# Eight and eight batches per expert group, the second bias on VectorE, and one register per tile load

**Profile.** How to read it: one execution, slowest core, us unless ns; L and a number is a source line. 1 busy time by engine, 2 the same in 40 slices (tenths; PEclk the granted TensorE clock), 3 DMA queues, 4 the chain that set the end, 5 groups by cost and what they waited for, 6 DMA issues and landing times.

```text
span 815.6 us, 16915 instructions
## 1 busy us (share of the span) xinstructions
PE 700.8 (86%) x5793; PEld 510.9 (63%) x5793; DVE 551.8 (68%) x1253; ACT 428.0 (52%) x798; POOL 473.7 (58%) x616
## 2 busy tenths in 40 slices
PE   3586879999999998988988888999898996999991
PEld 2562546657666575565654657575757785999881
DVE  7563788888888888888888883837444534446643
ACT  1135466575665745646546375666666452555550
POOL 1202155686686776966856653656667675764441
PEclk9675999999999988989989799999999997999996
DMA  4475784847758527346245278533352554677844
GB/s 159 85 197 163 182 210 127 217 134 199 192 175 203 138 78 180 102 104 141 79 86 126 92 240 217 142 113 122 101 174 73 181 177 130 197 200 230 259 124 116
DMA packets 127433, 125.67 MB, mean 154 GB/s; under 512 B 15684, under 2 KB 104668, under 8 KB 127348
## 3 DMA queue, kind: packets, MB, share of 16 engines
q1 hardware_dynamic: 118772, 114.42, 51.6%
q0 software_dynamic: 4992, 8.48, 3.1%
q10 hardware_dynamic: 3584, 1.70, 0.7%
HBM read 77.64 MB, written 48.34 MB: 154 GB/s over the span
## 4 chain that ended last, share of the span: by engine, by line
PE 54%; DVE 18%; SPq 7%; ACT 6%; issue 6%; DMA 6%; ACTq 2%; POOL 1%; DVEq 0%; POOLq 0%
PE small L651 9%; DVE max_a L1134 8%; PE small L582 7%; PE sums L503 6%; PE big L490 4%; PE big L350 4%; PE small L568 3%; PE big L352 3%; PE big L351 3%; PE big L364 3%; PE big L466 2%; ACTq L842 2%; DMA k_stack<-parts_dram 1%; PE small L649 1%; DMA buffer<-y_dram 1%
## 5 line engine op out<-in xcount | busy, mean ns | idle before, releaser
L1134 DVE TENSOR_REDUCE max_a<-big 128x4 f32<-128x1024 f32 x99 | 117.8, 1218 | 44.3 <-PE big L466 44.2
L849 ACT ACTIVATE probs<-big 128x1024 f32<-128x1024 f32 x112 | 108.4, 1031 | 69.4 <-PE big L490 69.1
L1537 POOL TENSOR_TENSOR buffer<-buffer,max_b 128x1024 f32<-128x1024 f32 x32 | 60.8, 1901 | 50.8 <-DVE max_b L1211 50.8
L1580 POOL DMA_INDIRECT xs_dram<-xn,slots x64 | 64.8, 1012 | 32.9 <-DVE slots L1293 18.0
L503 PE MATMUL sums<-probs,v_cols 128*32 128x256 f32 x1024 | 83.4, 399 | 0.4 <-ACT probs L849 0.4
L651 PE MATMUL small<-setup_or_hidden 128*128 128x128 f32 x544 | 79.6, 290 | 0.0
L651 PEld LDWEIGHTS small<-setup_or_hidden 128*128 128x128 f32 x544 | 66.7, 193 | 4.7
L1497 POOL TENSOR_TENSOR rstd_b<-moments_b,eps_col 128x2 f32<-128x2 f32 x32 | 6.3, 195 | 109.0 <-DVE moments_b L1178 108.9
L1590 POOL DMA_INDIRECT y_dram<-key_or_y,places x48 | 48.1, 1002 | 29.6 <-ACT key_or_y L920 13.5
L582 PE MATMUL small<-buffer 128*128 128x128 f32 x512 | 61.2, 278 | 0.0
L1545 POOL TENSOR_TENSOR buffer<-buffer,rec_b 128x1024 f32<-128x1024 f32 x32 | 60.8, 1901 | 0.1
(11 more groups left out here) (278 smaller groups left out, 1908.4 us busy)
## 6 DMA issues: line engine op xcount, KB each, us to landing
fold_gh<-w_dram SPq DMA_DIRECT2D x21, 512.0 KB
setup_or_hidden<-w SPq DMA_DIRECT2D x34, 258.0 KB
buffer<-a_all SPq DMA_DIRECT2D x16, 512.0 KB, 5.8
buffer<-u_all SPq DMA_DIRECT2D x16, 512.0 KB, 3.7
u_all<-buffer SPq DMA_DIRECT2D x30, 256.0 KB, 3.6
parts_dram<-parts SPq DMA_DIRECT2D x32, 192.0 KB, 3.7
q_stack<-parts_dram SPq DMA_DIRECT2D x32, 192.0 KB, 4.5
k_stack<-parts_dram SPq DMA_DIRECT2D x32, 192.0 KB, 5.1
```

What stands on the lines that cost most here:

```text
L849: eng.activation(probs[u % NPROB][:, :, :].rearrange("p h s -> p (h s)"), big.at("key", b, u)[:, :], ACT.Exp, scale=SCALE_A).then_inc(sem[ ...
L1134: eng.tensor_reduce(max_a[:, m, h0:h0 + 4].rearrange("p (a half) -> p half a", half=2), big.at("max", b, u)[:, :].rearrange("p (half a t) ...
L1537: eng.tensor_tensor(s_b[:, m, :, :], s_b[:, m, :, :], max_b[:, m, :].unsqueeze(2).to_broadcast([P, NX, T2]), ALU.subtract).then_inc(sem["s ...
L1580: eng.indirect_dma_start(xs_dram[GROUP_OF[b]], bass.IndirectOffsetOnAxis(ap=slots[:, b, at:at + 1], axis=0), xn3[b % 2][:, m, :], None, bo ...
```

**Old kernel.**

| what | value |
|---|---|
| time, median of 3 runs | 820.22 us (819.9 to 820.6) |
| profiled execution, its own time | 817.52 us |
| span of its profile | 815.6 us |
| TensorE busy | 700.8 us (86%) |
| VectorE busy | 551.8 us (68%) |
| ScalarE busy | 428.0 us (52%) |
| GpSimd busy | 473.7 us (58%) |
| TensorE clock granted, mean | 0.926 |
| DMA over the span | 154 GB/s |

**Task.**

```python
def reference(x, ctx, mask, ...):
    x = x + attn(layernorm(x), W_q, W_k, W_v, W_out)
    x = x + xattn(layernorm(x), ctx, mask, Wq, bq, Wk, bk, Wv, bv, Wo, bo)
    return x + ffn(layernorm(x), w_router, w1, b1, w2, b2)

def ffn(h, w_router, w1, b1, w2, b2):
    values, indices = top_k(h @ w_router.T, 2)
    weights = softmax(values)
    combine = sum(one_hot(indices, 8) * weights[..., None], axis=-2)
    mixed = 0
    for e in range(8):
        h1 = gelu(h @ w1[e].T + b1[e])
        mixed = mixed + combine[:, e] * (h1 @ w2[e].T + b2[e])
    return mixed
```

**Modification.** The groups are eight and eight batches; the count of tiles stays 46. 18 tiles run in iterations 9 to 15, two or three in each, and 28 behind the loop. Fillers end two iterations earlier. The matmuls with b2 are gone: b2 comes as 128 more columns of the w2 load, the same in each partition, and VectorE adds it where it copies the result of the down projection out of PSUM, a copy that ScalarE made before. One register holds expert and place of a tile, and a tile takes three DMAs instead of four. The two expert outputs of a token lie beside each other in DRAM, so that a fetch is one DMA. For the last group GpSimd and ScalarE multiply by the gates and VectorE adds. The order of calls in the loop changes on every engine; TensorE's and VectorE's is shown here.

```diff
-GROUPS = (10, 6)
+GROUPS = (8, 8)
...
-BESIDE = {11: 3, 12: 4, 13: 4, 14: 5, 15: 5}
+BESIDE = {9: 2, 10: 2, 11: 3, 12: 3, 13: 3, 14: 3, 15: 2}
 NW = 4
 NY = 8
-
-WARM = {"turn_x2": {j: 8 for j in range(5, 11)}, "rank": {j: 8 for j in range(0, 5)}, "turn_p": {j: 8 for j in range(0, 11)}}
+W2 = FB * D + D + FB
+
+WARM = {"turn_x2": {j: 8 for j in range(5, 9)}, "rank": {j: 8 for j in range(0, 5)}, "turn_p": {j: 8 for j in range(0, 9)}}
...
-                eng.matmul(ps[:, m * D:(m + 1) * D], ones_b[0:NPIECE, :], b2_of(t), start=True, stop=False)
                 for f in range(FB):
                     last = eng.matmul(ps[:, m * D:(m + 1) * D], hidden[t % 2][:, f, m * P:(m + 1) * P],
-                                      w2_of(t)[:, f * D:(f + 1) * D], start=False, stop=(f == FB - 1))
+                                      w2_of(t)[:, f * D:(f + 1) * D], start=(f == 0), stop=(f == FB - 1))
             last.then_inc(sem["down"], 1)
...
             l, a, bb, d, c = j + 4, j + 2, j + 1, j, j - 1
             t = [tile_at(j, k) for k in range(5)]
+            turn_s(t[0])
             if j == -4:
                 fold(0, fxk, fxq)
                 fold(1, fxk, fxq)
-            times_v(a - 1, 7)
-            max_scores(a, 6)
-            values(a)
-            turn_o(bb)
-            turn_s(t[0])
             turn_s(t[1])
-            max_scores(a, 7)
-            up(t[0])
-            if j == -4:
-                vectors()
-            turn_attn(bb)
             for n in UNITS.get(j, ())[0:1]:
                 key_side(n)
                 value_side(n)
+            turn_attn(bb)
+            up(t[0])
+            turn_x3(d - 1)
+            turn_s(t[2])
+            project(bb)
             if j == -2:
                 for n in range(4):
                     key_side(n)
                     value_side(n)
-            turn_x3(d - 1)
-            project(bb)
-            turn_s(t[2])
+            turn_s(t[3])
+            if j == -4:
+                vectors()
             up(t[1])
             turn_max(a)
-            turn_s(t[3])
             route(c)
+            up(t[2])
             turn_x(l)
+            down(t[0])
             for n in UNITS.get(j, ())[1:2]:
                 key_side(n)
                 value_side(n)
-            up(t[2])
-            down(t[0])
-            warm(bb, "turn_x2")
             rank(c)
+            max_scores(a + 1, 0)
             up(t[3])
+            turn_p(d, 0)
+            down(t[1])
+            warm(bb, "turn_p")
             turn_x2(bb)
-            max_scores(a + 1, 0)
-            warm(bb, "turn_p")
-            down(t[1])
-            turn_p(d, 0)
+            turn_p(d, 1)
+            warm(bb, "rank")
             down(t[2])
-            turn_p(d, 1)
             turn_p(d, 2)
-            warm(bb, "rank")
             turn_p(d, 3)
-            turn_s(t[4])
             cross_scores(bb, 0)
+            key_scores(a, 0)
             down(t[3])
-            key_scores(a, 0)
             qk(l)
             key_scores(a, 1)
             max_scores(a + 1, 1)
             cross_scores(bb, 1)
-            up(t[4])
             key_scores(a, 2)
             max_scores(a + 1, 2)
             cross_out(d)
+            turn_s(t[4])
             max_scores(a + 1, 3)
             times_v(a, 0)
-            down(t[4])
             key_scores(a, 3)
             times_v(a, 1)
+            down(t[4])
             key_scores(a, 4)
+            if j == -4:
+                fold(2, fxv, fxo)
+                fold(3, fxv, fxo)
+                value_bias()
             times_v(a, 2)
             key_scores(a, 5)
             times_v(a, 3)
             key_scores(a, 6)
             times_v(a, 4)
-            if j == -4:
-                fold(2, fxv, fxo)
-                fold(3, fxv, fxo)
-                value_bias()
             key_scores(a, 7)
             times_v(a, 5)
             max_scores(a + 1, 4)
             times_v(a, 6)
             max_scores(a + 1, 5)
+            times_v(a, 7)
+            max_scores(a + 1, 6)
+            values(a + 1)
+            turn_o(bb + 1)
+            max_scores(a + 1, 7)
+            warm(bb + 1, "turn_x2")
+            up(t[4])
...
-        def keep_y(t):
-            if t is None:
-                return
-            ac.wait_ge(*stored(t % NY, t))
-            ac.wait_ge("down", t + 1)
-            eng.activation(y[t % NY][:, :, :].rearrange("p m d -> p (m d)"), small.at("down", t)[:, 0:TN // P * D],
-                           ACT.Copy).then_inc(sem["y"], 1)
+        def weigh_second(b):
+            ac.wait_ge("gate_2", b + 1)
+            ac.wait_ge(f"y_in_{b % 4}", 16 * (b // 4 + 1))
+            for m in range(ST):
+                last = eng.activation(yb[b][:, 1, m, :], yb[b][:, 1, m, :], ACT.Copy, scale=gates[:, b, 1, m:m + 1])
+            last.then_inc(sem["weighed_1"], 1)
...
+        def add_weighed(b):
+            for k in range(2):
+                ve.wait_ge(f"weighed_{k}", b + 1 - FIRST[-1])
+                if k:
+                    ve.wait_ge("combine_0", b + 1)
+                eng.tensor_tensor(x3_all[:, b, :, :], x3_all[:, b, :, :], yb[b][:, k, :, :], ALU.add).then_inc(
+                    sem["combine" if k else "combine_0"], 1)
+
+        def keep_y(t):
+            if t is None:
+                return
+            ve.wait_ge(*loaded_in(t))
+            ve.wait_ge(*stored(t % NY, t))
+            ve.wait_ge("down", t + 1)
+            eng.tensor_tensor(y[t % NY][:, :, :], small.at("down", t)[:, 0:TN].rearrange("p (m d) -> p m d", d=D),
+                              w2_of(t)[:, FB * D:FB * D + D].unsqueeze(1).to_broadcast([P, TN // P, D]),
+                              ALU.add).then_inc(sem["y"], 1)
+
         def combine(b):
             ve.wait_ge("gate_2", b + 1)
-            ve.wait_ge(f"y_in_{b % 4}", 32 * (b // 4 + 1))
+            ve.wait_ge(f"y_in_{b % 4}", 16 * (b // 4 + 1))
...
-            max_keep(a, 6)
             normalise(bb)
+            place_rows(t[0])
             split_s(t[0])
-            place_rows(t[0])
-            max_keep(a, 7)
+            sum_p(d, 1)
             split_s(t[1])
-            if j == 0:
-                split_b2()
-            sum_p(d, 1)
-            split_max(a)
-            place_rows(t[1])
-            residual(bb)
             if j == -4:
                 query_side()
                 split_wqk()
                 spread_biases()
                 keep_fold(0)
                 keep_fold(1)
-            split_s(t[2])
-            invert_sums(d)
             if j == -4:
                 split_ctx()
                 keep_vectors()
-            place_rows(t[2])
+            max_keep(a, 7)
+            split_max(a)
+            invert_sums(d)
+            split_s(t[2])
             split_s(t[3])
+            residual(bb)
             for n in UNITS.get(j, ())[0:1]:
                 value_keep(n)
-            any_keep(bb)
-            place_rows(t[3])
             choose(c)
+            place_rows(t[1])
             if j == -2:
                 for n in range(4):
                     value_keep(n)
             split_xt(l)
-            norm_a(l + 1)
+            place_rows(t[2])
+            any_keep(bb)
+            keep_y(t[0])
             give_slots(c)
+            max_keep(a + 1, 0)
+            keep_y(t[1])
             split_x2(bb)
-            max_keep(a + 1, 0)
             keep_p(d, 1)
             for n in UNITS.get(j, ())[1:2]:
                 value_keep(n)
+            norm_a(l + 1)
+            keep_y(t[2])
+            split_s(t[4])
+            keep_y(t[3])
+            place_rows(t[3])
             keep_p(d, 3)
             masked(d + 1, 0)
+            place_rows(t[4])
             max_keep(a + 1, 1)
-            split_s(t[4])
             rest_qk(l)
+            masked(d + 1, 1)
             max_keep(a + 1, 2)
-            masked(d + 1, 1)
             max_keep(a + 1, 3)
-            place_rows(t[4])
+            if j == -4:
+                keep_fold(2)
+                keep_fold(3)
+                keep_value_bias()
             cross_residual(d)
             sum_p(d + 1, 0)
             max_keep(a + 1, 4)
             max_keep(a + 1, 5)
-            if j == -4:
-                keep_fold(2)
-                keep_fold(3)
-                keep_value_bias()
-        for t in range(sum(BESIDE.values()), len(TILES)):
-            split_s(t)
-            split_late(t)
-            place_rows(t)
+            max_keep(a + 1, 6)
+            keep_y(t[4])
+        split_late(LATE)
+        split_s(LATE)
+        place_rows(LATE)
+        for t in range(LATE, len(TILES)):
+            if t > LATE + 1:
+                keep_y(t - 2)
+            if t + 1 < len(TILES):
+                split_late(t + 1)
+                split_s(t + 1)
+                place_rows(t + 1)
             if t in COMBINED_LATE:
                 combine(COMBINED_LATE[t])
+        keep_y(len(TILES) - 2)
+        keep_y(len(TILES) - 1)
         for b in range(FIRST[-1], NB):
-            combine(b)
```

(142 more changed lines are left out.)

98 lines of the change are left out of this document (39 added, 59 removed).

**Forecast.** TensorE was taken to set the pace behind the loop and, with VectorE nearly as full, mostly in the loop. Loop -18, tiles behind it +4, waits there -4, end +2 make -16: 804 us, range 790 to 820.

**Outcome.** Run time went down by 4.2%.

The changed kernel takes 787.77 us (median of 10 runs, 780.35 to 793.07) and the kernel before 820.76 us (median of 10, 819.48 to 822.99): a ratio of 0.9578, with a 95% interval from 0.9549 to 0.9607. The ratio is that of the means of the runs in the fast state, which leaves out the one at 793.07 us. The profiled execution took 784.23 us with a span of 782.4 us.

What follows compares the result with a forecast made beforehand.

Steps and rivals of the forecast that it cites:

- The price of a bias matmul: Down projections: each three-row b2 matmul takes 0.16 us; dropping two gives about 0.3 us a tile, 14 us over 46 tiles.
- TensorE alone sets the pace behind the loop: Expert tiles behind the attention loop: TensorE sets the pace, two tiles following each other in 4.14 us.
- two waits that it saw in the chain: Behind the loop: two 3.3 us waits for reloaded expert outputs; shorter commands and earlier splitting of the next tile return 4 us.
- Three tiles fewer in the loop: Attention loop: three tiles fewer at 4.14 us each, -12.4 us.
- 32 fillers fewer: Attention loop: 32 filler matmuls fewer at no more than 0.13 us each, -4 us.
- more tiles behind the loop: Behind the loop: 28 tiles at 3.84 us against 25 at 4.14, +4 us.
- its 80%: Attention loop: about 80% of 22 us counted, -18, as VectorE is nearly as full and two iterations newly get tiles.
- The rival of the prediction: Loop: VectorE's new order delays scores' maxima, 1 us in each of 16 iterations; 826 us; chance of slower by over 0.2%: 0.13.
- The end, +2 us: Kernel's end: eight batches instead of six left, multiplications shared among three engines but two more batches fetched, +2 us.

**Why the prediction had the direction right and the size wrong.**

The prediction gave 804 us, 16 less than before, and 33 were measured. The main cause of the measured gain is two cuts that only pay together: 92 bias matmuls left TensorE, and the sync engine's queue issues a tile in fewer commands. With the bias matmuls alone taken out of the kernel before it took 808.2 us instead of 821, and the stage of tiles behind the loop stayed at 102.3 us; with the queue shortened as well, 788.8 us, and that stage took 82.5. This is nearly the changed kernel's 787.8 us, though b2 is added nowhere in these two runs. The new split (eight and eight batches instead of ten and six) and the new order of work, with the bias addition on VectorE, nearly cancel each other: +6.6 and -7.6 us.

- **The price of a bias matmul was mis-sized: this is the step that failed.** The prediction took 0.16 us, the difference between the 1.25 us from one half of a down projection to the other and the 1.09 us that its fp32 matmuls fill. The 1.09 us contained part of the price, since the fp32 matmul behind the bias matmul is late too: without bias matmuls the same half fills 0.89 us, and the period of a tile fell from 4.14 to 3.42 us, 0.36 per bias matmul. Behind the loop 28 x (0.72 - 0.30) = 12 us were missed, in the loop up to 18 x 0.42 = 8. With the matmuls put back into the changed kernel it took 817.1 us, 29 more, where the prediction gives 14 for all 46 tiles. That their removal from the kernel before gave 13 us, close to these 14, is luck: there the stage behind the loop gained nothing, since another limit took TensorE's place.
- **That TensorE alone sets the pace behind the loop was right of the kernel before, and would have been wrong of its successor.** Without bias matmuls, but with two register loads and four DMAs per tile and two DMAs per fetch of expert outputs, the sync engine's queue needs 3.53 us a tile and 4.50 with a fetch; with one register load and three DMAs it needs 2.35 us a tile. TensorE, at 3.42, waited for the longer queue, and the 25 tiles took 102.3 us as before. The prediction gave the shorter queue a share of 4 us for two waits that it saw in the chain; it was worth 19.4 us in the old program (808.2 to 788.8) and 24 us in the new one (811.8 with the long queue, 787.8 with the short). The sum spent TensorE's gain without asking for the next limit. That the direction came out right is in part luck: with the new split and no bias matmuls, but the long queue, the old program took 818.7 us, no faster than before (ratio 0.9982, 0.9954 to 1.0011), and the change happened to move that limit as well.
- **Three tiles fewer in the loop, -12.4 us, 32 fillers fewer, -4, more tiles behind the loop, +4.** The new split alone, with its fewer fillers, bias matmuls and the long queue, took 830.6 us, 10 more than before. With the bias matmuls out and the short queue it still costs 6.6 us (795.4 against 788.8). In one execution each, 9.6 us apart, the stage from batch 7 to 15 gives 8.3 us, the three tiles behind the loop take 10.6, the way there 2.8, the end with eight batches 2.3, and the part up to batch 7, where the split changes nothing, 2.1. So the three tiles and the fillers gave half of the 16.4 us that the prediction set down for them ahead of its 80%, and since the granted clock there was 0.96 instead of 0.94, part of that half may be the clock. Moving tiles to a stage where TensorE has no slack gave nothing here. The fillers were not changed alone.
- **The new order.** What is left between 795.4 and 787.8 us is the order of work, the bias on VectorE with the wider w2 load, and the multiplications spread over three engines: 7.6 us, nearly all between batches 7 and 15 (288.4 to 279.5). These were not taken apart. The rival of the prediction, that VectorE's new copies hold up the scores' maxima in the loop and the kernel ends at 826 us, did not occur: the loop became shorter with 18 us more of VectorE's work in the whole kernel, TensorE waited 4.5 us for the combined maxima where it had waited 8.7, and 2.7 us for the new copies. The 826 us do not follow from the rival's own terms either: 820 - 16 + 16 makes 820, with the end already in the 16.
- **The end, +2 us,** was right: +2.7 in the profiled executions.
- By the runs the way from 821 to 788 us is: bias matmuls -13, short queue -19, split +7, order, the bias on VectorE and the rest -8. The steps were measured in this sequence; with the new order in place the first two are worth more each (29 and 24 us), since TensorE waits for whichever of the two limits is left.

**What to carry to other kernels.**

A small matmul's price is the growth of the period around it, from the last matmul ahead to the second one behind, and not its own record nor the gap next to it. When a change takes time from the engine that sets the pace, work out from the trace what every other engine needs per period, above all the queue that issues the loads: the sync engine's 3.53 us a tile stood 15% below TensorE's 4.14 and was invisible in the chain, and it was above the 3.42 that TensorE needs without bias matmuls. The Trainium skill, "DMA: Bandwidth & Descriptors", Rules for kernel authors, says that spreading DMAs over issuing engines only saves sequencer issue time; here that time was what bound the stage without bias matmuls, and cutting it was worth 19 us (spreading it was not tried).

**What the runs showed of the hardware.**

- A matmul of three rows between full ones cost 0.36 us in bf16 and 0.61 in fp32, one of 128 rows in bf16 0.125 us. With two matmuls of 128 rows against zeros the changed kernel took 793.6 us in one execution, 6 more than without, where three rows cost 29. So a bias padded to 128 rows might have stayed on TensorE for some 6 us, an estimate that leaves out the load of the padded bias.
- The Trainium skill, "TensorE: Matmul & The Clock Gate", Why this matters for your kernels, says that a single matmul of 32 rows takes the time of one of 128. The records of single matmuls agree, with three rows in place of 32: 0.22 to 0.23 us for three rows and for 128. But in a stream of full matmuls the one of three rows cost 0.23 us more of the period than the one of 128.
- On the sync engine a DMA command took 0.30 to 0.39 us of record, a tile with two register loads and four DMAs 3.53 us of the queue, and one with one register load and three DMAs 2.35.
- The DMA engines' share reached 1.00 at 330 GB/s in the changed kernel between 700 and 740 us, and 1.01 at 338 GB/s with the short queue in the old order, while TensorE stayed busy 40.00 of 40 and 20.00 of 20 us. So in these stretches TensorE and the DMA engines are both full.
- The changed kernel's runs spread over 780 to 793 us and go with the granted clock, from 0.938 in the fastest to 0.913 in the slowest. The kernel before spread over 819 to 823 us beside them, and over 816 to 827 us in 19 other runs, from 0.929 in the fastest to 0.919 in the slowest.
